# Attention scores contracted as 128+128+32 rows, with the last 32 as two row tiles of the array

## What was changed

The scores of a head take two matmuls with all 128 rows and one with 32 rows. The operands are laid out to match: `q_t` and `k_t` have 128 partitions with two parts, in which rows 0 to 95 of part 0 are q high by k high, its rows 96 to 127 and rows 0 to 63 of part 1 are q low by k high, and rows 64 to 127 of part 1 are q high by k low for dimensions 0 to 63. The last 32 dimensions of q high by k low lie in `q_c` and `k_c`, at the row tile that `rest(g, n)` gives, where n is the pair of heads (0, 1 or 2, 3). Their matmuls go in the order of heads 0, 2, 1, 3, so that neighbours use different row tiles and different PSUM banks. `q_scratch` keeps pairs of heads outside the group. A batch of q comes by 8 DMAs and one of k by 8, in pieces of 128 values (512 bytes) of one part, where it was 4 and 1 with both parts together; parts that serve twice are loaded twice. TensorE waits for a batch's q and k at its first group. q of batch b+2 is issued in the third group of batch b and k in the fourth; the `q_c` part of batch 1 is issued behind the last spill.

```diff
--- before.py
+++ after.py
@@ -29,6 +29,7 @@
 TOK = QUAD * P
 HEADS = B * KV
 HI, LO = 0, 1
+TWO = P // 2
 CTX, LAT = 0, 1
 UNIT = 1024
 KV_UNIT = KC * P
@@ -181,8 +182,10 @@
 
     o_raw, o_w_lo, o_w_hi = (place("o_raw", 72, [P, HQ // P * D]), place("o_w_lo", 72, [P, HQ // P * D], F32R),
                              place("o_w_hi", 96, [P, HQ // P * D], F32R))
-    q_t = [place(f"q_t{i}", at, [HD, KV, G, 2, P], F32R) for i, at in enumerate((120, 48))]
-    k_t = [place(f"k_t{i}", at, [HD, KV, 2, 2, P], F32R) for i, at in enumerate((136, 64))]
+    q_t = [place(f"q_t{i}", at, [P, 2, 2, KV, 2, P], F32R) for i, at in enumerate((120, 48))]
+    k_t = [place(f"k_t{i}", at, [P, 2, KV, 2, P], F32R) for i, at in enumerate((136, 64))]
+    q_c = [place(f"q_c{i}", at, [P, 2, 2, P], F32R) for i, at in enumerate((165, 46))]
+    k_c = [place(f"k_c{i}", at, [P, 2, 2, P], F32R) for i, at in enumerate((144, 146))]
     val = [place(f"val{i}", at, [P, 2, 2, HKV], F32R) for i, at in enumerate((151, 24))]
     probs = [place(f"probs{i}", at, [P, G, 2 * P]) for i, at in enumerate((157, 161, 12))]
     p_t = [place(f"p_t{i}", at, [P, 2, 2, G * P], F32R) for i, at in enumerate((30, 38))]
@@ -192,7 +195,7 @@
     o_t = [place(f"o_t{i}", at, [P, 2, KV, G, P], F32R) for i, at in enumerate((167, 183))]
 
     x2_dram = nc.dram_tensor("x2_scratch", [B * P, D], F32, kind="Internal").ap()
-    q_dram = nc.dram_tensor("q_scratch", [B, HD, KV, G, 2, P], F32, kind="Internal").ap()
+    q_dram = nc.dram_tensor("q_scratch", [B, HD, 2, KV, 2, 2, P], F32, kind="Internal").ap()
     k_dram = nc.dram_tensor("k_scratch", [B, HD, KV, 2, 2, P], F32, kind="Internal").ap()
     v_dram = nc.dram_tensor("v_scratch", [B, P, 2, 2, HKV], F32, kind="Internal").ap()
 
@@ -227,12 +230,12 @@
         kmax_ready, kmax_t, kscale_ready, diag_ready, spread, kernel_scale_out, kernel_done = sems(
             "kmax_ready kmax_t kscale_ready diag_ready spread kernel_scale_out kernel_done")
         kt_in, v_in = ([sem(f"{n}{i}") for i in range(2)] for n in ("kt_in", "v_in"))
-        qt_in = [[sem(f"qt_in{i}{g}") for g in range(KV)] for i in range(2)]
+        qt_in = [sem(f"qt_in{i}") for i in range(2)]
         x2c_in = [sem(f"x2c_in{i}") for i in range(4)]
         stored = [sem(f"stored{i}") for i in range(4)]
         f_scale, f_root, rounded, clipped, whole = sems("f_scale f_root rounded clipped whole")
-        s_mm, max_done, exp_done, inv_done, scaled, pt_mm, pt_hi, pt_lo, pv_mm, o_hi, o_lo = sems(
-            "s_mm max_done exp_done inv_done scaled pt_mm pt_hi pt_lo pv_mm o_hi o_lo")
+        s_mm, s_rest, max_done, exp_done, inv_done, scaled, pt_mm, pt_hi, pt_lo, pv_mm, o_hi, o_lo = sems(
+            "s_mm s_rest max_done exp_done inv_done scaled pt_mm pt_hi pt_lo pv_mm o_hi o_lo")
         moved = [[sem(f"moved{g}{c}") for c in range(3)] for g in range(KV)]
         wo_mm, x3_done, f_mv, f_eps, f_rstd, xq_done, xqt_mm, xqt_out, y_mm, y_scaled, y_biased, out_scale, out_step, \
             out_done, f_step, bias_step = sems(
@@ -276,6 +279,10 @@
 
         def z_of(b):
             return z_sb[:, b, :] if b < QUAD else t[:, b, :]
+
+        def rest(g, n):
+            at = TWO * (g // 2) + P // 4 * n
+            return slice(at, at + P // 4)
 
         def scores(j):
             return psum[:, S_BANK[j % 2]:S_BANK[j % 2] + 2, :].rearrange("p a (h s) -> p (a h) s", s=2 * P)
@@ -309,7 +316,7 @@
                         g, c = (n // 3, n % 3) if kind == "Q" else (None, n)
                         for rows, dims, head in ((slice(0, HD), slice(0, HD), c),
                                                  (slice(HD, P), slice(32 * c, 32 * c + 32), 3)):
-                            where = q_dram[b:b + QUAD, dims, g, head] if kind == "Q" else \
+                            where = q_dram[b:b + QUAD, dims, head // 2, g, head % 2] if kind == "Q" else \
                                 k_dram[b:b + QUAD, dims, head, half]
                             sp.dma_start(where.rearrange("b d p t -> d b (p t)"),
                                          stage[slot][rows].rearrange("r b p t -> r b (p t)").bitcast(F32))\
@@ -327,22 +334,47 @@
                 def load_q(b):
                     if b >= 2:
                         sp.wait_ge(s_mm, KV * (b - 1))
+                        sp.wait_ge(s_rest, KV * (b - 1))
                     elif b == 1:
                         sp.wait_ge(proj_mm, KV_END[1])
                     else:
                         sp.wait_ge(kernel_done, 1)
                         sp.wait_ge(spread, 2)
-                    for g in range(KV):
-                        sp.dma_start(q_t[b % 2][:, g].bitcast(F32), q_dram[b][:, g]).then_inc(qt_in[b % 2][g], 16)
+                    to, arrived = q_t[b % 2][:].rearrange("p a n g h t -> p a (n g h) t").bitcast(F32), qt_in[b % 2]
+                    q_src = q_dram[b].rearrange("d n g h p t -> d (n g h) p t")
+                    sp.dma_start(to[0:HD, 0], q_src[:, :, HI]).then_inc(arrived, 16)
+                    sp.dma_start(to[HD:P, 0], q_src[0:P - HD, :, LO]).then_inc(arrived, 16)
+                    sp.dma_start(to[0:TWO, 1], q_src[P - HD:HD, :, LO]).then_inc(arrived, 16)
+                    sp.dma_start(to[TWO:P, 1], q_src[0:TWO, :, HI]).then_inc(arrived, 16)
+                    if b != 1:
+                        load_q_rest(b)
+
+                def load_q_rest(b):
+                    for n in range(2):
+                        q_src = q_dram[b][TWO:HD, n].rearrange("d g h p t -> d (g h) p t")
+                        for g in range(0, KV, 2):
+                            sp.dma_start(q_c[b % 2][rest(g, n)].rearrange("d g h t -> d (g h) t").bitcast(F32),
+                                         q_src[:, 2 * g:2 * g + 4, HI]).then_inc(qt_in[b % 2], 16)
 
                 def load_k(b):
                     if b >= 2:
                         sp.wait_ge(s_mm, KV * (b - 1))
+                        sp.wait_ge(s_rest, KV * (b - 1))
                     elif b == 1:
                         sp.wait_ge(proj_mm, KV_END[1])
                     else:
                         sp.wait_ge(ffn_mm, B)
-                    sp.dma_start(k_t[b % 2][:].bitcast(F32), k_dram[b]).then_inc(kt_in[b % 2], 16)
+                        sp.wait_ge(bias_done, B)
+                    to, arrived = k_t[b % 2][:].rearrange("p a g c t -> p a (g c) t").bitcast(F32), kt_in[b % 2]
+                    k_src = k_dram[b].rearrange("d g c p t -> d (g c) p t")
+                    sp.dma_start(to[0:HD, 0], k_src[:, :, HI]).then_inc(arrived, 16)
+                    sp.dma_start(to[HD:P, 0], k_src[0:P - HD, :, HI]).then_inc(arrived, 16)
+                    sp.dma_start(to[0:TWO, 1], k_src[P - HD:HD, :, HI]).then_inc(arrived, 16)
+                    sp.dma_start(to[TWO:P, 1], k_src[0:TWO, :, LO]).then_inc(arrived, 16)
+                    for g in range(0, KV, 2):
+                        for n in range(2):
+                            sp.dma_start(k_c[b % 2][rest(g, n)].rearrange("d g c t -> d (g c) t").bitcast(F32), k_src[TWO:HD, 2 * g:2 * g + 4, LO])\
+                                .then_inc(arrived, 16)
 
                 def load_v(b):
                     if b >= 2:
@@ -440,6 +472,8 @@
                 spill(KV_END[1] + 4, KV_END[1] + 6)
                 load_v(0)
                 spill(KV_END[1] + 6, N_PROJ)
+                sp.wait_ge(proj_mm, N_PROJ)
+                load_q_rest(1)
                 load_v(1)
                 for b in range(4):
                     load_x2(b)
@@ -452,8 +486,9 @@
                         if g == 1 and 1 <= b and b + 1 < B:
                             load_v(b + 1)
                         if g == 2 and b + 2 < B:
+                            load_q(b + 2)
+                        if g == 3 and b + 2 < B:
                             load_k(b + 2)
-                            load_q(b + 2)
                         if g == 3 and b >= 4:
                             load_x2(b)
                         if g == 3 and b >= 3:
@@ -1564,9 +1599,9 @@
 
                 def head_scores(j):
                     b, g = divmod(j, KV)
-                    pe.wait_ge(qt_in[b % 2][g], 16 * (b // 2 + 1))
                     if g == 0:
-                        pe.wait_ge(kt_in[b % 2], 16 * (b // 2 + 1))
+                        pe.wait_ge(qt_in[b % 2], 128 * (b // 2 + 1))
+                        pe.wait_ge(kt_in[b % 2], 128 * (b // 2 + 1))
                     if j >= 2:
                         pe.wait_ge(exp_done, j - 1)
                     elif j == 0:
@@ -1574,11 +1609,18 @@
                     else:
                         pe.wait_ge(kernel_done, 1)
                         pe.wait_ge(kernel_scale_out, 1)
-                    for h in range(G):
-                        ins = products(nc, scores(j)[:, h, :].rearrange("p (c t) -> p c t", c=2), [
-                            ([q_t[b % 2][:, g, h, part, :] for part in (HI, LO)],
-                             [k_t[b % 2][:, g, :, part, :] for part in (HI, LO)])])
```

(13 more changed lines are left out.)

## The program it belongs to

```python
# hidden = concat([context, latents], axis=1): 256 tokens a batch; B=8, H=16, KV=4, HD=96, G=H//KV=4
q = (latents @ Wq.T).reshape(b, q_len, H, HD)
k = (hidden @ Wk.T).reshape(b, s_len, KV, HD)
v = (hidden @ Wv.T).reshape(b, s_len, KV, HD)
scores = jnp.einsum('bkgqd,bksd->bkgqs', q, k) * scale
attn = jax.nn.softmax(scores, axis=-1)
out = jnp.einsum('bkgqs,bksd->bkgqd', attn, v)
return out.reshape(b, q_len, H * HD) @ Wo.T
```

## Baseline

| what | value |
|---|---|
| median of 3 runs | 406.63 us (404.51 to 406.91) |
| profiled execution, its own time | 404.92 us |
| its span | 402.8 us |
| TensorE busy | 389.1 us (97%) |
| TensorE weight loads | 326.1 us (81%), beside matmuls |
| VectorE busy | 271.8 us (67%) |
| ScalarE busy | 210.1 us (52%) |
| GpSimd busy | 177.3 us (44%) |
| granted TensorE clock, mean | 0.993 of full |
| chain that ended last | TensorE 81%, VectorE 9%, DMA 4%, ScalarE 2%, SyncE queue 2% |
| DMA | 45,776 packets, 77.48 MB on SyncE's queue, 61.9% of the 16 engines' time |
| loads of q_t | 32 of 384 KB, median 8.4 us from issue to landing |
| loads of k_t | 8 of 768 KB, median 5.9 us |

### Profiler output for the unedited kernel

One profiled execution on the slowest core, in us unless ns is written; L12 is line 12 of the kernel. 1 busy time (PEld: TensorE's weight loads), 2 busy tenths in 40 slices (PEclk: granted clock), 3 DMA queues, 4 the chain that ended last, 5 costly groups with the idle time before them and its releaser, 6 DMA issues.

```text
span 402.8 us, 6391 instructions
## 1 busy us (share of the span) xinstructions
PE 389.1 (97%) x2148; PEld 326.1 (81%) x2148; DVE 271.8 (67%) x529; ACT 210.1 (52%) x517; POOL 177.3 (44%) x159
## 2 busy tenths in 40 slices
PE   8999999999999999999999999999999999999991
PEld 6778798788888889888888788878888888878890
DVE  2898969568354457523577468678687678858887
ACT  4874558635233314444677466556466465564330
POOL 0697756955200000282344243246536465365420
PEclk9999999999999999999999999999999999999997
DMA  8999825154436999799958674653937559220112
GB/s 270 396 398 410 318 75 195 41 156 174 132 113 204 317 398 311 214 345 315 306 186 198 157 188 94 194 144 112 242 88 202 144 154 252 89 69 23 24 61 78
DMA packets 46095, 78.40 MB, mean 195 GB/s; under 512 B 4720, under 2 KB 29424, under 8 KB 45168
## 3 DMA queue, kind: packets, MB, share of 16 engines
q1 hardware_dynamic: 45776, 77.48, 61.9%
q10 hardware_dynamic: 288, 0.52, 0.4%
HBM read 45.48 MB, written 29.36 MB: 186 GB/s over the span
## 4 chain that ended last, share of the span: by engine, by line
PE 81%; DVE 9%; DMA 4%; ACT 2%; SPq 2%; issue 1%; POOL 0%; DVEq 0%; POOLq 0%
PE psum L104 16%; PE psum L106 16%; PE psum L105 16%; PE psum L1597 6%; PE psum L1625 5%; PE psum L1627 5%; PE psum L1626 4%; DMA o_t<-o_t 3%; PE psum L1510 2%; PE psum L1512 2%; PE psum L1511 2%; PE psum L1452 2%; DMA hid_raw<-in_ctx_quads 2%; PE psum L1670 2%; PE psum L1498 1%
## 5 line engine op out<-in xcount | busy, mean ns | idle before, releaser
L529 POOL TENSOR_TENSOR probs<-probs,small_all 128x1024 f32<-128x1024 f32 x32 | 60.7, 1896 | 81.2 <-DVE small_all L1139 81.2
L737 ACT ACTIVATE probs<-psum,small_all 128x256 f32<-128x256 f32 x128 | 59.3, 485 | 3.8 <-DVE small_all L1132 3.8
L746 ACT CAST p_t<-psum 128x512 fp32r<-128x512 f32 x64 | 34.5, 592 | 36.5 <-PE psum L1597 36.5
L1151 DVE TENSOR_TENSOR o_t<-psum,o_t 96x512 fp32r<-96x512 f32 x32 | 22.0, 686 | 44.1 <-ACT o_t L753 44.1
L1064 DVE SCALAR_TENSOR_TENSOR stage<-psum,stage 128x512 fp32r<-128x512 f32 x24 | 16.6, 691 | 40.7 <-ACT stage L706 40.7
L1144 DVE TENSOR_TENSOR p_t<-psum,p_t 128x512 fp32r<-128x512 f32 x64 | 40.8, 678 | 0.0
L1132 DVE TENSOR_REDUCE small_all<-psum 128x4 f32<-128x1024 f32 x32 | 38.8, 1212 | 2.1 <-PE psum L106 1.5
L104 PE MATMUL psum<-hid_hi,q_hi 128*128 128x512 f32 x96 | 38.2, 398 | 0.0
L106 PE MATMUL psum<-hid_hi,q_lo 128*128 128x512 f32 x96 | 37.5, 391 | 0.0
L104 PE MATMUL psum<-k_t,q_t 96*128 96x256 f32 x128 | 37.5, 293 | 0.0
L105 PE MATMUL psum<-hid_lo,q_hi 128*128 128x512 f32 x96 | 37.5, 390 | 0.0
(11 more groups left out here) (200 smaller groups left out, 1018.9 us busy)
## 6 DMA issues: line engine op xcount, KB each, us to landing
q_t<-q_scratch SPq DMA_DIRECT2D x32, 384.0 KB, 8.4
q_scratch<-stage SPq DMA_DIRECT2D x24, 384.0 KB, 7.3
v_scratch<-stage_v SPq DMA_DIRECT2D x16, 384.0 KB, 3.4
k_t<-k_scratch SPq DMA_DIRECT2D x8, 768.0 KB, 5.9
val<-v_scratch SPq DMA_DIRECT2D x8, 768.0 KB, 4.5
k_scratch<-stage SPq DMA_DIRECT2D x12, 384.0 KB, 3.7
q_raw<-in_w_q SPq DMA_DIRECT2D x6, 512.0 KB, 9.4
q_scratch<-stage SPq DMA_DIRECT2D x24, 128.0 KB, 7.8
```

The costliest lines, as they stand in the source:

```text
L529: nc.gpsimd.tensor_tensor(probs[j % 3][:], probs[j % 3][:], rinv[j % 2][:].unsqueeze(2).to_broadcast([P, G, 2 * P]), ALU.mult)\
L737: ins = nc.scalar.activation(probs[j % 3][:, h, :], scores(j)[:, h, :], ACT.Exp, bias=neg_max[j % 2][:, h:h + 1], accum_out=rsum[j % 2][:, ...
L746: nc.scalar.copy(p_t[j % 2][:, HI, c, :], bank(PT_BANK[c])).then_inc(pt_hi, 1)
```

## Expected

The prediction took TensorE to set the pace in attention. From 406.6 us it took off 4 us for the array and added 7 us lost to the first two batches' loads: 409.6 us, range 399 to 423.

## Timing with the edit

The edit cost 15.7% of the run time.

| | before | after |
|---|---|---|
| median | 405.91 us (4 runs, 404.51 to 406.91) | 468.81 us (4 runs, 467.79 to 470.49) |
| span of the profiled execution | 402.8 us | 466.3 us |
| TensorE busy | 389.1 us, 97% | 410.0 us, 88% |
| granted TensorE clock, mean | 0.993 | 0.936 |
| DMA packets, bytes on SyncE's queue | 45,776, 77.48 MB | 100,688, 87.97 MB |

The ratio of the times is 1.1566, with a 95% interval of 1.1542 to 1.159: the change costs 63 us.

What follows compares the result with a forecast made beforehand.

Steps and rivals of the forecast that it cites:

- the lead: Later attention batches: TensorE needs q and k 23 us after the first load is issued, so these batches should hold.
- The size of the loads: A batch's q and k loads: 3.5 MB instead of 2.25 MB, about 16 us by bytes alone.
- bad tail: q and k loads: 512-byte runs so slow that loads outlast 23 us; 2 us for each of six batches and more, 422 us.
- The start of the attention: First two batches, loaded while projections spill q: TensorE waits for stage slots or q and k, 7 us lost.
- The gain in the array: Attention scores: ten slots for twelve save 7.7 us over 32 groups; less 3.8 us for shape changes, about 4 us kept.
- two changes of shape: Scores of each head group: two array shape changes cost 0.06 us each, half a slot, 3.8 us in all.
- the pairs at full value: Scores of each head group: four 32-row matmuls, run side by side, cost two slots, saving 0.24 us.

## Review

### Why the prediction was wrong

The prediction was 409.6 us with a range of 399 to 423; the kernel takes 468.8 us, 63 us (15.7%) more than before. Slower was the likeliest side by a little, but the size was missed by far.

**The main cause** is that a batch of q and k no longer arrives in the time between its issue and its first scores. The change loads 3.5 MB a batch where 2.25 MB were loaded, in 512-byte runs. That takes 20.7 us from the first issue to the last landing, and TensorE comes for it after 15.4 us. Six batches wait, for 35.8 us in all, and about 12.5 us more, 2.1 us for each wait, go with the clock, which is granted at half (1.2 GHz) in and behind it. The loads of the first two batches fill the engines while the projections spill q, and TensorE waits there for stage slots, again with the clock at half behind it: 12.7 us. With the scores put back to twelve ordinary matmuls and the loads kept, the kernel took 470.7 us; with the loads of before and only the scores changed it took 407.7 us, against 404.8 us. So nearly all of the loss is in the loads, with their order and their waits. Issued one head group earlier, the same loads gave 431.1 us: the shortage of lead carries 38 of the 63 us.

**The step that failed most: the lead.** The prediction said that TensorE needs a batch 23 us after the first issue, so that the later batches hold with 16 us of loads. 23 us is the length of a whole batch, four groups of 5.8 us. The trace of before had the right number: the loads of the fourth batch are issued from 233.0 us and its first scores start at 246.9 us, 13.9 us later. It is 10.4 us for the third batch and 15.1 us for the later ones. The loads stand in the third group of a batch on SyncE's queue, behind a move that waits for TensorE to end that group, so they go out in the fourth; the scores run two groups ahead of everything else. Of the four groups from batch to batch some two and a half are left. The loads of before took 13.3 us of those 13.9 us, and 11.4 to 12.7 us in the later batches: a slack of 0.6 to 3.6 us, and none in the third batch, whose last quarter of q landed 3.0 us after its first scores and was not needed until its last group. 16 us would have fitted in no batch.

**The size of the loads** was put at 16 us by bytes and came out at 19.7 to 20.7 us. By bytes from what the whole of a batch took in before, 11.4 to 13.3 us, it would have been 18 to 21 us (an estimate: 3.5 MB for 2.25 MB is 1.56 times). The engines were filled by q and k for 18.2 us where before had 9.6 us. A kernel that loads the same bytes by the same number of loads, but from contiguous runs of 2 to 8 KB, filled them for 15.6 us and still took 457.7 us: two thirds of the growth are there without short runs. The run length, which the prediction kept for its bad tail, has the rest. In the kernel before, 512-byte runs without more bytes cost 1.1 us only (ratio 1.0027).

**The bad tail** named the right mechanism, loads that outlast their lead, and priced it at 2 us a batch. A batch lost 8.4 us: 6.0 us of waiting on average, 2.1 us that go with the lowered clock, which the prediction left out, and 0.3 us of array work.

**The start of the attention** was right in kind and too small: 7 us were forecast for the first two batches, and the first transpose of the attention came 12.7 us late. TensorE waited 8.1 us there, in three waits, and had the clock at half for 10.2 us.

**The gain in the array** was put at 0.24 us a group, less 0.12 us for two changes of shape, 4 us in all. It came out as a loss of 0.6%, about 2.5 us (interval 0.45 to 0.78%). The 32-row matmuls go in pairs of two row tiles. The tiles of a pair did start together, 0.003 us apart. That agrees with the Trainium skill, TensorE: Matmul & The Clock Gate, section Why this matters for your kernels, whose row on small contractions has them run concurrently in separate row groups with starts at most 4 ns apart. But a pair takes 0.22 us and not one slot of 0.12 us: the weights of the next pair begin to load only 0.11 us after this pair's start. Before and behind the tiles 0.09 us more pass each. The Trainium skill, TensorEngine Tiling (Array Packing), section Key Properties, says that changing the tiling mode drains TensorE; the trace agrees, with 0.21 us from the last full matmul to the first row tile in place of 0.12 us. Two pairs and two changes are 0.52 us, where four full matmuls were 0.48 us, and the eight transposes behind them take 0.85 us instead of 0.79 us. The prediction had the pairs at full value and the changes at 0.06 us instead of 0.09 us each, and had nothing for the transposes.

What stays open: the change also makes the first group wait for all of q, where before each group waited for its own quarter. No kernel was run with only that restored. The trace of before bounds what this does with its own loads: it would have held up the third batch by 3.0 us and no later one (an estimate from the landings above). In the kernel after, the last load to land is one of k, which the first group needs in any case, so it can't be the cause there. With k issued ahead of q the kernel still took 469.4 us; there k was in more than 5 us before TensorE came and the wait was for q alone, so loads and waits cut by group could have shortened it. Nor was a kernel run with more bytes in before's own number of loads and order.

### What to carry to other kernels

Before operands are duplicated or padded to fill the array, read the lead of their loads in the timeline, from issue to the first instruction that needs them, and subtract what the loads take now. Take the landing of the last load, not the median of one. Here at most 3.6 us of slack stood against 7 to 9 us more from first issue to last landing, while the most that the array could have given was 0.24 us of a 5.8 us group. A wait that recurs in each batch can also cost the clock behind it, here about 2.1 us for each wait of 4.3 to 10.0 us.

Two pairs of row tiles between matmuls of 128 rows cost a little more than what they replace, 0.52 us for 0.48 us. By the 0.22 us from pair to pair, a longer train of pairs with new weights each would save 0.02 us of 0.24 us a pair (an estimate; no longer train was run).

### What the runs showed of the hardware that was not expected

Long runs did not make these loads fast. A packet of 8 KB took 521 ns in before and 566 ns in the kernel with contiguous runs, one of 4 KB 270 and 276 ns, one of 512 bytes 41 ns in the kernel after. For one engine these are 15.7 and 14.5, 15.2 and 14.8, and 12.5 bytes a ns. Going from 4 or 8 KB to 512 bytes costs some 15 to 20% of the rate here, not a multiple. In the same stretch of before the loads of v, 6 KB packets to all 128 partitions, took 268 ns, 22.9 bytes a ns; why q and k are slower was not tried.

Loads of 512-byte runs are slower to issue as well. The eight loads of q held SyncE's queue for 8.8 us, one of them for 2.5 us, and the same eight from contiguous runs for 4.3 us; k's first load went out 11.8 us behind q's first, against 6.5 us. Yet with k put ahead of q the time stayed at 469.4 us.

The eight transposes right behind the row tiles took 0.85 us where they took 0.79 us behind full matmuls, in the kernel after and in the one with only the scores changed. Nothing else in them was changed; why they are slower was not tried.
